# One padding write for two experts in place of two, in the attention of a vision tower with experts

### What is the reference?

```python
h = _L0_tok_ref(x, ...)                                # layer norm, 768 -> 256, layer norm
h = _layernorm(h + _L0_attn_ref(h, w_qkv, w_o, log_xi))# 16 heads of 16, causal, 36 tokens an image
h = _layernorm(h + _L0_ffn_ref(h, ...))                # shared expert + 6 of 64 experts per token
```

```python
topk_w, topk_i = lax.top_k(masked_scores, 6)
comb = jnp.zeros((T, 64)).at[jnp.arange(T)[:, None], topk_i].add(topk_w / topk_w.sum(...))
h = silu(einsum('th,eih->eti', x, eg_w)) * einsum('th,eih->eti', x, eu_w)
routed = einsum('eti,ehi,te->th', h, ed_w, comb)
```

### What was edited?

The two padding writes of a visit become one transfer. Its destination is a view of `dispatched_rows` with 128 rows of two regions (partition, expert, columns), its source the same zero tile, read twice by a broadcast. ScalarE's wait counts 32 + 1 transfers instead of 64 + 1.

```diff
             sp.wait_ge(S["zeros_set"], 1)
-            pads = sent.rearrange("(b m) n -> b m n", m=P)
+            pads = sent[0:SPARE, :].rearrange("(e c m) n -> c m e n", c=CAP // P, m=P)[0]
+            zeros = xe[:, 0, 0, :].rearrange("p (a n) -> p a n", a=1).to_broadcast([P, 2, ROW])
 
             def set_pads(t, n, u):
-                for k in range(EXPERTS // (IMAGES // 2)):
-                    e = 2 * t + k
-                    first = e * (CAP // P)
-                    rows = pads[bass.ds(first, 1), :, :] if not isinstance(t, int) else pads[first:first + 1, :, :]
-                    sp.dma_start(rows.rearrange("a m n -> (a m) n"), xe[:, 0, 0, :]).then_inc(S["pads_out"], 16)
+                both = pads[:, bass.ds(2 * t, 2), :] if not isinstance(t, int) else pads[:, 2 * t:2 * t + 2, :]
+                sp.dma_start(both, zeros).then_inc(S["pads_out"], 16)
...
-                    act.wait_ge(S["pads_out"], 16 * (EXPERTS + 1))
+                    act.wait_ge(S["pads_out"], 16 * (EXPERTS // 2 + 1))
```

### Where does the old version spend its time?

One profiled execution on the slowest core, in us unless ns is written; L12 is line 12 of the kernel. 1 busy time (PEld: TensorE's weight loads), 2 busy tenths in 40 slices (PEclk: granted clock), 3 DMA queues, 4 the chain that ended last, 5 costly groups with the idle time before them and its releaser, 6 DMA issues.

```text
span 735.6 us, 18163 instructions
## 1 busy us (share of the span) xinstructions
PE 629.0 (86%) x4372; PEld 524.8 (71%) x4373; DVE 447.6 (61%) x1612; ACT 303.1 (41%) x635; POOL 428.1 (58%) x496
## 2 busy tenths in 40 slices
PE   6999999999878676766429999999999999994685
PEld 5788667778656565655318888888888888883553
DVE  3866378888739777777743445545445445443574
ACT  0122455655527666565403333343333333331122
POOL 2666376676712777777751555555655566555243
PEclk9999999999959999998968999999999999998799
DMA  8996276555531443332235676866776655552894
GB/s 293 368 298 204 72 191 174 154 133 145 145 116 59 125 136 129 125 119 99 104 122 151 229 233 182 267 181 227 216 236 205 185 161 162 165 158 87 326 398 174
DMA packets 85817, 133.36 MB, mean 181 GB/s; under 512 B 13584, under 2 KB 65040, under 8 KB 85776
## 3 DMA queue, kind: packets, MB, share of 16 engines
q1 hardware_dynamic: 39792, 66.23, 29.2%
q10 hardware_dynamic: 32544, 29.81, 13.9%
q0 software_dynamic: 13440, 36.83, 13.8%
HBM read 134.21 MB, written 54.83 MB: 257 GB/s over the span
## 4 chain that ended last, share of the span: by engine, by line
PE 53%; issue 18%; POOL 16%; DMA 4%; DVE 4%; ACT 3%; SPq 1%; ACTq 0%; POOLq 0%; DVEq 0%
PE bank L1302 20%; PE bank L1318 9%; PE bank L1280 5%; PE bank L1104 5%; POOL dispatched_rows L516 5%; POOL shared L496 5%; PE bank L1243 3%; POOL rs L467 3%; PE bank L1310 2%; POOL sc L504 2%; ACT dsp L638 2%; PE bank L1122 2%; PE bank L1213 1%; DMA dispatched_rows<-dsp,desti 1%; DMA xe<-dispatched_rows 1%
## 5 line engine op out<-in xcount | busy, mean ns | idle before, releaser
L526 POOL DMA_INDIRECT expert_rows<-shared,ids x172 | 165.1, 960 | 132.2 <-DVE shared L1063 99.5
L1302 PE MATMUL bank<-shared,pr 128*128 x688 | 164.6, 383 | 0.0
L1302 PEld LDWEIGHTS bank<-shared,pr 128*128 128x128 f32 x688 | 125.2, 192 | 14.1 <-issue 0.4
L1053 DVE TENSOR_SCALAR kept_ids<-xe,lowest,cst 128x1 uint32<-128x1 uint32 x172 | 39.1, 269 | 149.6 <-ACT pr L653 141.8
L516 POOL DMA_INDIRECT dispatched_rows<-dsp,desti x108 | 106.8, 989 | 31.8 <-issue 30.9
L467 POOL TENSOR_TENSOR rs<-ve,minus_half 128x1 f32<-128x1 f32 x72 | 50.0, 696 | 90.7 <-DVE ve L734 89.3
L647 ACT ACTIVATE pr<-bank 128x512 f32<-128x512 f32 x86 | 51.4, 598 | 90.6 <-PE bank L1280 88.0
L1318 PE MATMUL bank<-shared,pr 128*128 x344 | 88.4, 380 | 0.0
L653 ACT ACTIVATE pr<-bank 128x256 f32<-128x256 f32 x86 | 33.0, 384 | 101.7 <-PE bank L1302 101.7
L1280 PE MATMUL bank<-cst,xe 128*128 128x128 f32 x344 | 52.7, 277 | 10.8 <-DMA xe<-dispatched_rows 10.8
L1318 PEld LDWEIGHTS bank<-shared,pr 128*128 128x128 f32 x344 | 58.7, 190 | 4.5
(11 more groups left out here) (171 smaller groups left out, 1166.9 us busy)
## 6 DMA issues: line engine op xcount, KB each, us to landing
shared<-w_moe SPq DMA_DIRECT2D x172, 384.0 KB
xe<-dispatched_rows ACTq DMA_DIRECT2D x172, 129.0 KB
shared<-expert_rows SPq DMA_DIRECT2D x18, 768.0 KB, 5.9
dispatched_rows<-xe SPq DMA_DIRECT2D x65, 129.0 KB, 2.9
shared<-patches_t SPq DMA_DIRECT2D x18, 384.0 KB, 5.1
shared<-patches SPq DMA_DIRECT2D x18, 384.0 KB, 5.6
shared<-v_rows SPq DMA_DIRECT2D x96, 72.0 KB
expert_rows<-shared,ids POOLq DMA_INDIRECT x172
```

Of the source, the lines that this page charges most:

```text
L526: pool.indirect_dma_start(ys, bass.IndirectOffsetOnAxis(ap=ids2[:, u, i:i + 1], axis=0), ye[:, u, i, :], None).then_inc(y_sent[u], 16)
L1302: last = pe.matmul(banks[2 + u % 2][:, i * 2 * INTER:(i + 1) * 2 * INTER], xeT[:, u % 2, i, c, :], w[:, c * 2 * INTER:(c + 1) * 2 * INTER] ...
```

### How long did it take before?

| what | value |
|---|---|
| time, median of 3 | 738.41 us (735.52 to 740.53) |
| profiled execution | 737.71 us, span 735.6 us |
| attention, from first load of v to last `ao` | 91.2 to 209.3 us |
| PE busy in 120:140, 140:160, 160:180 us | 20.00, 20.00, 19.81 us |
| PE busy in 180:200, 200:210 us | 17.75, 6.76 us |
| granted TensorE clock in 180:200, 200:210 us | 1.00, 0.71 |
| loop visits of SyncE, first loads at | 138.74 (visit 16) to 199.21 us (visit 31) |
| first `shift` of pairs 13 and 27 on GpSimd | 137.99, 190.09 us |
| one padding write: median issue, issue to landing | 0.356 us, 2.9 us |
| padding writes | 65 of 129 KB |

### What was expected?

The prediction took SyncE's issuing, slower than TensorE's pace, to delay the attention's end; TensorE bounds its middle. Savings of 6.0 + 0.7 + 0.5 = 7.2 us take 738.4 to 731.2 us, range 727.5 to 738.0.

### What happened to the run time?

The edit saved 0.52% of the run time.

| | before | after |
|---|---|---|
| time, median of 20 runs | 739.71 us | 735.62 us |
| ratio, 95% interval | | 0.9948 (0.9935 to 0.9962) |
| span of the profiled execution | 735.6 us | 731.7 us |
| first load of v (start of the attention) | 91.17 us | 92.39 us |
| from there to the last load of v | 108.04 us | 101.23 us |

The kernel became 0.52% faster by the ratio, 3.8 us of 739.71 (the medians differ by 4.1), about half of the 7.2 us forecast. In the profiled executions the attention, from its first load to the next stage's first, is 3.5 us shorter. The other differences scatter: over all kernels profiled here the attention began at 91.2 to 92.5 us, and the projection stage took 171.5 to 173.5 us without any order that follows the change.

A forecast was written before the change was run, and what follows sets the result against it.

The forecast's parts named there:

- The cause: Attention loop: SyncE's visits average about 4.0 us against TensorE's 3.7 a pair; one issue less (0.46 us) stops the lag.
- the 6.8 us of waits at `ao`: Last four pairs: VectorE's three waits for stores stand on the path to the end; nearly all should go, 6.0 us counted.
- the forecast had 2.1: Last four pairs of the attention: without projections they want only about 2.1 us each.
- The 0.7 us at the start of the attention: Third load of v, behind two pairs of padding writes and on the chain, comes 0.8 us forward, 0.7 counted.
- the 0.5 us for TensorE's clock: TensorE's clock, 0.71 in 200 to 210 us after the stall's gaps; full speed there may give back 0.5 us.
- The rival on the slower side: First visits: 256-row writes hold DMA engines, loads of v land 1 us later, issue backs up; ends near 741 us.
- the wide write issues in about the time of a narrow one: SyncE's padding issue in each visit: about 0.46 us for one wide write against 0.91 for two narrow ones.

### Why was the prediction half right, and its size twice too large?

**The cause was right.** The prediction said that SyncE's issuing is slower than TensorE's pace, that SyncE falls behind through the attention and that the last pairs pay for it. One issue less in each visit of SyncE is the main cause of the 3.8 us measured (0.52%, ratio 0.9948 with an interval of 0.9935 to 0.9962). A visit of SyncE fell from 3.70 to 3.27 us, its last load of v is issued 101.2 us after the first instead of 108.0, and the attention up to the next stage's first load fell from 118.0 to 114.5 us. It is the time that SyncE takes to issue, not the bytes: with all padding writes moved out of the attention it took 114.8 us, as with wide writes in it. With the wide write split into two halves of 64 partitions, the same bytes, SyncE's visit took 4.22 us, the attention 133.3, and the kernel 752.05 us beside 739.28 for the one before. With the wide write in the sixteen looped visits alone the attention took 114.9.

The Trainium skill, "DMA: Bandwidth & Descriptors", section "Issuing engines are not separate DMA queues", says that spreading transfers over issuing engines saves only the time of the sequencer that starts them, "which is usually small relative to the DMA itself". Here that time was what counted: in the visit of 3.70 us the seven issues take 3.03 us, in that of 3.27 us the six take 2.48, though a padding write lands only 2.9 us after its issue. The Trainium skill, "Perfetto Trace Analysis", section "DMA Instruction — HWDGE (DVE, Sync)", adds that the window of such an instruction ends when the sequencer is free, and that the data's movement is not in it; the trace agrees, with 0.356 us of issue beside 2.9 us to the landing.

**The step that failed: the 6.8 us of waits at `ao` were summed as if each stood on the path (6.0 us of the sum).** VectorE writes the attended rows of a pair into one of the four slots of `ao`, and waited there three times for SyncE's late store of an earlier pair. These waits all went, and the last `ao` came 2.9 us earlier, the next stage's first load 3.5 us. Counted from the first load of v in each kernel, the 3.5 us were gained in four stretches: 0.20 up to the `shift` of pair 28 (GpSimd's subtraction of the row maxima), 2.26 from there to the `shift` of pair 31, the last, 0.24 from there to the `ao` of pair 30, and 0.82 from there to the next stage's first load. Four things stood behind it.

- The second and third wait (1.75 and 2.59 us) ran beside another chain. Before, the chain of waits passes from the last `shift` (201.44 us) over ScalarE to TensorE at 204.07 and 205.18 us, and to the write of `ao` at 207.09; it has no wait at `ao` in it, and TensorE waited for a write of `ao` only once, 0.15 us. The first wait, 2.48 us, held back the scores of a following pair, for whose maxima GpSimd then waited 2.20 us: from the `shift` of pair 28 to that of pair 31 it was 9.07 us before and 6.81 after, 2.26 less. From that last `shift` to the last `ao` it was 7.41 and 6.97 us, 0.44 less.
- What lateness cost directly was smaller. The next stage's first load stands in SyncE's queue behind the stores of pair 30. Before, SyncE was still issuing the stores of earlier pairs when pair 30 was written: VectorE was done at 207.51 us, its stores went out at 208.30. After, they went out 0.03 us behind VectorE (206.06 us). This is nearly all of the 0.82 us gained between that `ao` and the next stage's first load.
- A wait at `ao` is no price by itself. With eight slots of `ao` and the two narrow padding writes none was left, and the kernel took 738.66 us beside 738.45 for the one before (ratio 1.0004): GpSimd then waited for the loads of v of the same late queue. With the change and one 4 KB issue more in each visit 3.6 us of waits at `ao` came back, and the attention took 114.9 us, no more than 0.4 longer.
- SyncE's catching up, 6.8 us at the last load of v, is paid only as far as it was what came last. When SyncE is in time, GpSimd paces the last pairs: `shift` and masked copy of v without a pause, 2.27 us a pair, where the forecast had 2.1. With no padding write to issue at all the attention was no shorter.

**The 0.7 us at the start of the attention was not there.** The third load of v, behind two pairs of padding writes, was to come 0.8 us earlier and shorten the chain. GpSimd's two waits for early loads (3.3 us) went, but by pair 13 the attention was 0.1 us ahead (first `shift` 46.82 us after the first load before, 46.71 after) and by pair 27 0.2. TensorE, busy for 40.00 of the 40 us from 120 to 160 us in both kernels, was the bound there and had absorbed the delay. The chain after the change runs over TensorE's projections in this stretch and not over the loads (three pieces of 2.15 to 2.19 us between 91.6 and 100.1 us). A link of the chain of before is worth only what separates it from the next chain.

**Of the 0.5 us for TensorE's clock about 0.25 came, and full speed did not.** The forecast took the gaps of the stall for the reason of the low clock. In 200 to 205 us the granted clock was 0.92 before and 0.83 after, in 205 to 210 us 0.50 in both: the lower level of 1.2 GHz. Work comes thinly in the last pairs with or without the stall (TensorE idle 0.65 and 0.64 us ahead of its last two transposes after the change), and at that level the chain's last group of matmuls took 1.59 us in both kernels. The clock fell at about 204.2 us before, 5.0 us ahead of the next stage's first load, and at 203.3 after, 3.6 us ahead of it. So the chain's last six transposes, on which it fell, took 1.10 us before and 0.85 after. These 0.25 us are the 0.24 gained between the last `shift` and the `ao` of pair 30. In the next stage the clock was 0.50 in 218 to 220 us before and already 1.00 in 217 to 218 after; whether that shortened the stage the runs do not tell, as it took 171.5 to 173.5 us over all kernels.

**The rival on the slower side did not come.** It had the wide writes hold up the loads behind them. The wide write lands 3.1 us after its issue (median) where the narrow ones took 2.9, and GpSimd waits less for the loads of v, not more (4.2 us in all before, 0.9 after). That the wide write issues in about the time of a narrow one came true: 0.394 us beside 0.356.

What stays open: the exact lateness at which SyncE begins to cost. Between 104.6 and 108.0 us from the first load of v to the last no run lies, and two kernels at 104.2 and 104.6 us have attentions of 115.9 and 114.9, which single profiled executions do not separate. A hint is the time from the last load of v to the last `ao`: 10.1 us before, 9.3 with eight slots, 10.2 with the two halves, but 14.0 after the change. By that, an estimate, the last load of v may come some 4 us later than after the change before the last pairs hang on it alone. One issue of 4 KB more in each visit did not settle the size of the cost either: its attention of 114.9 us fits as well if issue time were nothing, and only SyncE's own rows (its visit rose from 3.27 to 3.60 us, its last load of v from 101.2 to 104.6) show that it was later.

### What carries over to other kernels?

When a queue falls behind, ask how late it may be before anything ends later, and what comes last once it is in time; the gain is the distance to that next bound, not the sum of the waits that vanish. Waits on one late queue can show up at any buffer that it serves, so more buffers may only move them, as eight slots for four did here. Count the issue time of each transfer in a loop like work of an engine, from the profile's own rows for that shape.

### What did the runs show of the hardware?

The time to issue a transfer from SyncE did not follow its size. Medians: 0.356 us for 128 partitions with one row of 1,032 bytes each; 0.394 us for 128 partitions with two rows each; 0.298 us for four partitions with one row; but 0.608 us for 64 partitions with two rows each, half of the transfer that took 0.394. Why the half is dearer than the whole no run here shows. Written in two halves by partitions the padding made the kernel 1.7% slower (ratio 1.017) than written in two transfers by experts, as the kernel before does. The Trainium skill, "DMA: Bandwidth & Descriptors", section "Rules for kernel authors", advises against splitting one transfer into disjoint partition halves, since both halves run over the same DMA engines. The trace here agrees with the advice, though what it shows to be dear is the issue: 1.41 us in a visit for the two halves, 0.39 for the whole.
